# Weight products moved behind the scores' maximum, keys quantised on VectorE, and a half-filled last tile packed by heads

### Which function is being tuned?

```python
xq, xs = quant_act(query, 8)                 # scale = max|x| / 127 over the whole array
q, _ = quant_linear(xq, xs, wq, bq)          # the same for k and v
q, qs = quant_act(q, 8); k, ks_ = quant_act(k, 8); v, vs = quant_act(v, 8)
aw = jnp.einsum('ntd,nsd->nts', q * scaling, k)   # 16 heads of width 16
aw, aws = quant_act(aw, 8)
probs, ps = int_softmax(aw, aws, 8)          # integer exponential, then floor and sum
probs, ps = quant_act(probs, 8)
attn = jnp.einsum('nts,nsd->ntd', probs, v)
attn, as_ = quant_act(attn, 8)
out, _ = quant_linear(attn, as_, wo, bo)
# the block after it: y = x @ W.T + bias + (x @ la.T) @ lb.T, six such weights
# W = q / 7.5 - 1, times a scale for each group of 16
```

### What was edited?

Four things. Keys: ScalarE no longer turns them into rounded numbers; VectorE scales them to int16 and then masks them into the two bf16 copies, while ScalarE makes only the queries. Weights: products 1 and 2 leave the place ahead of the scores' peak, and all of 1 to 5 come after it, stored by ScalarE in turns 2 to 6 of the softmax loop. Values: their transposes use three PSUM banks without waiting for copies, and ScalarE copies them out after the loop. Last tile: its two positions hold heads 0 to 7 in partitions 0 to 63 and heads 8 to 15 in partitions 64 to 127, so that every operation on it has half the columns and TensorE half the products.

```diff
             for i, (a, n) in enumerate(HALVES):
-                dve.wait_ge(qk_biased.sem, qk_biased.done(2 * i + 1))
+                if i == 0:
+                    dve.wait_ge(qk_inv_ready.sem, qk_inv_ready.done(0))
+                nc.vector.tensor_scalar(k_whole[i][:, :, 0:n], l1_f[:, 2:4, a:a + n], small[:, 13:14], None, ALU.mult).then_inc(step.sem, step.one())
+                dve.wait_ge(step.sem, step.sofar())
                 for m in range(2):
-                    nc.vector.tensor_scalar(l1_kb[:, :, m, a:a + n], l1_f[:, 2:4, a:a + n], ROUND, odd_even[:, m:m + 1], ALU.subtract, ALU.mult)
-                nc.vector.tensor_scalar(l1_qb[:, :, a:a + n], l1_f[:, 0:2, a:a + n], ROUND, None, ALU.subtract).then_inc(qk_ready.sem, 1)
+                    nc.vector.tensor_scalar(l1_kb[:, :, m, a:a + n], k_whole[i][:, :, 0:n], odd_even[:, m:m + 1], None, ALU.mult)
+                dve.wait_ge(qk_biased.sem, qk_biased.done(i))
+                nc.vector.tensor_copy(l1_qb[:, :, a:a + n], q_whole[i][:, :, 0:n]).then_inc(qk_ready.sem, 1)
...
-            for a, n in HALVES:
-                for m in (1, 0):
-                    nc.scalar.activation(l1_f[:, 2 * m:2 * m + 2, a:a + n], l1_f[:, 2 * m:2 * m + 2, a:a + n], ACT.Identity,
-                                         bias=round_b[:, :], scale=small[:, 12 + m:13 + m]).then_inc(qk_biased.sem, 1)
+            for i, (a, n) in enumerate(HALVES):
+                nc.scalar.activation(q_whole[i][:, :, 0:n], l1_f[:, 0:2, a:a + n], ACT.Copy, scale=small[:, 12:13]).then_inc(qk_biased.sem, 1)
...
+        def heads(t):
+            return HEADS if t < NT - 1 else HEADS // 2
+
+        def places(t):
+            if t < NT - 1:
+                return [(c, s, 32 * s, c) for c in range(KD) for s in range(POS_TILE)]
+            return [(c, s, 64 * c + 32 * s, 0) for c in range(KD) for s in range(positions(t))]
...
             lora_product(pe, 0)
             pe.wait_ge(l1_s_ready.sem, l1_s_ready.done(NT - 1))
             lora_columns_tensor(pe)
-            lora_product(pe, 1)
-            lora_product(pe, 2)
             peak_tensor(pe, "scores", 2)
...
             lora_scalar(act, 0)
             lora_columns_scalar(act)
-            lora_scalar(act, 1)
-            lora_scalar(act, 2)
...
         def v_bank(i):
-            return psum[:, 7 - i % 2, :].bitcast(BF16).rearrange("p (t d) -> p t d", d=D)
+            return psum[:, [6, 2, 3][i], :].bitcast(BF16).rearrange("p (t d) -> p t d", d=D)
...
-                if 2 <= i < 5:
-                    lora_scalar(act, i + 1)
-                if 9 <= i < 12:
-                    n = min(4, NT - 4 * (i - 9))
-                    act.wait_ge(pv_v_turned.sem, pv_v_turned.done(i - 9))
-                    ...
+                if 2 <= i < 7:
+                    lora_scalar(act, i - 1)
+            act.wait_ge(pv_zeroed.sem, pv_zeroed.done(0))
+            for i in range(3):
+                n = min(4, NT - 4 * i)
+                act.wait_ge(pv_v_turned.sem, pv_v_turned.done(i))
+                ...
...
         def l1_pv_tensor(pe):
+            peak_tensor(pe, "probs", 1)
             pe.wait_ge(lora_stored.sem, lora_stored.done(2 * B * KD - 1))
             pe.wait_ge(pv_v_ready.sem, pv_v_ready.done(2))
-            peak_tensor(pe, "probs", 1)
...
         def lora_tensor(pe):
             pe.wait_ge(ffn_cols_ready.sem, ffn_cols_ready.done(0))
             nc.tensor.matmul(psum[:, 6, 0:4 * B * KD], ones, ffn_cols[:, :, :], start=True, stop=True).then_inc(ffn_cols_summed.sem, 1)
-            for i in range(3, 2 * B):
+            for i in range(1, 2 * B):
                 lora_product(pe, i)
```

More of the change, by code:

```diff
@@ L1701, in tower @@
         l1_kb = front[:, 1280:3840].bitcast(BF16).rearrange("p (c h n) -> p c h n", c=KD, h=2)
+        k_whole, q_whole = [[view(ring, 1024 + (2 * m + u) * 640, 640).bitcast(I16).rearrange("p (c n) -> p c n", c=KD) for u in range(2)] for m in range(2)]
         x_cand = sb("x_cand", [P, NT // 2])
@@ L1757, in l1_rows_vector @@
             peaked(4)
-            nc.vector.memset(l1_qb[:, :, TOKENS:PADDED], 0.0)
-            nc.vector.memset(l1_kb[:, :, :, TOKENS:PADDED], 0.0)
+            nc.vector.memset(sm_max[:, NT - 1, heads(NT - 1):HEADS], 0.0)
+            nc.vector.memset(sm_sum[:, NT - 1, heads(NT - 1):HEADS], 2.0 ** 20)
             dve.wait_ge(step.sem, step.sofar())
@@ L1858, in tower @@
         v_whole = l1_f[:, 3, :].bitcast(I16).rearrange("p (c n) -> p c n", c=KD)
+        def heads(t):
[4 more added lines that the diff above has]
+            return [(c, s, 64 * c + 32 * s, 0) for c in range(KD) for s in range(positions(t))]
         def score_banks(t):
-            return psum[:, 4 * (t % 2):4 * (t % 2) + 4, 0:P]
+            return psum[:, 4 * (t % 2):4 * (t % 2) + 4, 0:8 * heads(t)]
         def l1_score_vector(dve, step):
@@ L1865, in l1_score_vector @@
                 dve.wait_ge(l1_s_ready.sem, l1_s_ready.done(t))
-                nc.vector.tensor_reduce(sm_max[:, t, :], by_head(l1_s[:, t, :]), AX.X, ALU.max).then_inc(step.sem, step.one())
-                nc.vector.tensor_reduce(tile_peak[:, t:t + 1], l1_s[:, t, :], AX.X, ALU.max, apply_absolute_value=True).then_inc(l1_s_peaked.sem, 1)
+                nc.vector.tensor_reduce(sm_max[:, t, 0:heads(t)], by_head(l1_s[:, t, :], t), AX.X, ALU.max).then_inc(step.sem, step.one())
+                nc.vector.tensor_reduce(tile_peak[:, t:t + 1], l1_s[:, t, 0:heads(t) * IMAGES], AX.X, ALU.max, apply_absolute_value=True).then_inc(l1_s_peaked.sem, 1)
             dve.wait_ge(l1_s_peaked.sem, l1_s_peaked.done(NT - 1))
@@ L1881, in l1_score_tensor @@
                     pe.wait_ge(l1_s_ready.sem, l1_s_ready.done(t - 2))
[L1882 to L1888, removed]
+                for c, s, at, col in places(t):
+                    a = t * P + 32 * s
+                    for r in range(4):
+                        rows_r = slice(32 * r, 32 * r + 32)
+                        mm = nc.tensor.matmul(psum[at:at + 32, 4 * (t % 2) + r, col * 64:(col + 1) * 64],
+                                              l1_qb[rows_r, c, a:a + 32], l1_kb[rows_r, c, :, a:a + 32], start=True, stop=True)
                 mm.then_inc(l1_scored.sem, 1)
@@ L1899, in l1_score_scalar @@
                 act.wait_ge(l1_scored.sem, l1_scored.done(t))
-                nc.scalar.copy(l1_s[:, t, :].rearrange("p (c r x) -> p r c x", c=KD, r=4),
-                               score_banks(t).rearrange("p r (c x) -> p r c x", c=KD)).then_inc(l1_s_ready.sem, 1)
+                nc.scalar.copy(l1_s[:, t, 0:heads(t) * IMAGES].rearrange("p (c r x) -> p r c x", r=4, x=64),
+                               score_banks(t).rearrange("p r (c x) -> p r c x", x=64)).then_inc(l1_s_ready.sem, 1)
             lora_scalar(act, 0)
             lora_columns_scalar(act)
-            lora_scalar(act, 1)
-            lora_scalar(act, 2)
             act.wait_ge(v_inv_ready.sem, v_inv_ready.done(0))
@@ L1934, in tower @@
         pv_vb_ready, pv_v_turned, pv_v_ready = Count("pv_vb_ready", row_rstd, NT // 2), Count("pv_v_turned", l1_projected, 18), Count("pv_v_ready", l1_f_ready, 18)
-        sm_product, sm_doubled, sm_halved = Count("sm_product", qk_biased, 4), Count("sm_doubled", qk_ready, 2), Count("sm_halved", qk_inv_ready, 1)
+        sm_product, sm_doubled, sm_halved = Count("sm_product", qk_biased, 2), Count("sm_doubled", qk_ready, 2), Count("sm_halved", qk_inv_ready, 1)
         pv_scale_ready, pv_quant, pv_cast = Count("pv_scale_ready", row_ready, NT // 2), Count("pv_quant"), Count("pv_cast")
@@ L1943, in tower, with kept, by_head, over_keys @@
         C0 = 0.35815147
[L1945 to L1949, removed]
+        def kept(ap, t):
+            return ap[:, 0:heads(t) * IMAGES]
+        def by_head(ap, t):
+            return kept(ap, t).rearrange("p (g n) -> p g n", n=IMAGES)
+        def over_keys(ap, t):
+            return ap[:, t, 0:heads(t)].rearrange("p (g o) -> p g o", o=1).to_broadcast((P, heads(t), IMAGES))
         def l1_softmax_vector(dve, step):
@@ L1975, in shifted @@
                     dve.wait_ge(sm_whole.sem, sm_whole.done(t - 3))
-                nc.vector.scalar_tensor_tensor(by_head(sm_d[t % 3]), by_head(l1_s[:, t, :]), kq, over_keys(sm_shift[:, t, :]), ALU.mult, ALU.subtract).then_inc(sm_shifted.sem, 1)
+                nc.vector.scalar_tensor_tensor(by_head(sm_d[t % 3], t), by_head(l1_s[:, t, :], t), kq, over_keys(sm_shift, t), ALU.mult, ALU.subtract).then_inc(sm_shifted.sem, 1)
             shifted(0)
@@ L2006, in left_over @@
                     dve.wait_ge(sm_exp.sem, sm_exp.done(t - 3))
-                nc.vector.scalar_tensor_tensor(sm_r[t % 3], sm_v[t % 2], x0_neg, sm_d[t % 3], ALU.mult, ALU.add).then_inc(sm_left.sem, 1)
+                nc.vector.scalar_tensor_tensor(kept(sm_r[t % 3], t), kept(sm_v[t % 2], t), x0_neg, kept(sm_d[t % 3], t), ALU.mult, ALU.add).then_inc(sm_left.sem, 1)
             def exponential(t):
@@ L2012, in exponential @@
```

(54 more changed lines are left out.)

### Where does the old version spend its time?

The page is one execution under the profiler, slowest core; times in us unless marked ns, Lnnn a source line. Parts: engine busy times, 40 slices in busy tenths (PEclk is TensorE's granted clock), DMA queues, the critical chain, the costliest instruction groups (busy, mean ns, idle before and its releaser), DMA issues.

```text
span 504.1 us, 9608 instructions
## 1 busy us (share of the span) xinstructions
PE 396.7 (79%) x3584; PEld 285.0 (57%) x3584; DVE 308.7 (61%) x841; ACT 240.8 (48%) x508; POOL 153.7 (30%) x192
## 2 busy tenths in 40 slices
PE   5788877767698998999999974649931337799997
PEld 4566654555587874444466952234420235689996
DVE  2989878889573721222332276696899978446642
ACT  4345544456655411222221125961895867656561
POOL 4388773689611250000000361700100002214310
PEclk9999999899989998999999995755555558999999
DMA  8961111692007023011110144000000000000002
GB/s 257 381 222 18 20 24 26 248 427 82 3 0 280 25 90 115 22 42 44 43 42 22 52 125 204 1 4 0 1 0 0 3 4 2 0 1 1 1 22 78
DMA packets 18513, 36.95 MB, mean 73 GB/s; under 512 B 2424, under 2 KB 14916, under 8 KB 17060
## 3 DMA queue, kind: packets, MB, share of 16 engines
q1 hardware_dynamic: 17540, 33.85, 19.5%
q0 software_dynamic: 928, 2.49, 1.5%
HBM read 29.19 MB, written 5.90 MB: 70 GB/s over the span
## 4 chain that ended last, share of the span: by engine, by line
PE 50%; DVE 19%; ACT 11%; issue 9%; POOL 8%; DMA 2%; SPq 1%; DVEq 0%; ACTq 0%; POOLq 0%
PE psum L1404 9%; PE psum L1406 5%; PE psum L2533 5%; PE psum L2566 3%; PE psum L1036 2%; POOL front L1353 2%; POOL expert_rows L1346 2%; PE psum L2572 2%; PE psum L1444 2%; ACT experts L1836 2%; PE psum L2550 1%; PE psum L2399 1%; PE psum L2398 1%; PE psum L1461 1%; PE psum L908 1%
## 5 line engine op out<-in xcount | busy, mean ns | idle before, releaser
L1404 PE MATMUL psum<-experts,ring 128*64 x128 | 46.3, 505 | 0.6 <-ACT ring L1553 0.6
L1405 PE MATMUL psum<-experts,ring 128*64 128x512 f32 (+1 forms) x128 | 46.3, 505 | 0.0
L1353 POOL DMA_INDIRECT front<-expert_results,slot_of x10 | 9.9, 987 | 102.7 <-DMA expert_results<-ring 99.9
L1205 DVE TENSOR_TENSOR ring<-ring,psum 128x512 f32<-128x512 f32 x13 | 8.9, 688 | 50.4 <-PE psum L1405 34.2
L1444 PE MATMUL psum<-front,shared 128*128 128x256 f32 (+1 forms) x160 | 34.6, 370 | 0.0
L2533 PE MATMUL psum<-experts 128*128 128x256 f32 (+1 forms) x120 | 27.5, 372 | 4.6 <-ACT experts L2596 4.6
L1444 PEld LDWEIGHTS psum<-front,shared 128*128 128x128 f32 x160 | 29.2, 190 | 3.2
L1404 PEld LDWEIGHTS psum<-experts,ring 128*64 128x64 f32 x128 | 16.6, 140 | 22.3 <-issue 18.9
L654 PE MATMUL psum<-experts,ring 128*128 128x256 f32 x108 | 25.1, 382 | 3.5 <-DVE experts L508 1.5
L1406 PE MATMUL psum<-experts,ring 128*128 x80 | 27.7, 487 | 0.0
L2533 PEld LDWEIGHTS psum<-experts 128*128 128x128 f32 x120 | 21.8, 190 | 7.6 <-ACT experts L2596 5.4
(11 more groups left out here) (379 smaller groups left out, 1110.1 us busy)
## 6 DMA issues: line engine op xcount, KB each, us to landing
experts<-in_experts SPq DMA_DIRECT2D x8, 1536.0 KB, 12.8
experts<-in_x SPq DMA_DIRECT2D x9, 384.0 KB, 9.1
expert_rows<-zeros SPq DMA_DIRECT2D x1, 1664.0 KB, 14.3
ring<-expert_rows SPq DMA_DIRECT2D x26, 64.0 KB, 2.2
shared<-in_shared SPq DMA_DIRECT2D x1, 1536.0 KB, 17.4
experts<-in_ffn_q SPq DMA_DIRECT2D x1, 1536.0 KB, 6.3
experts<-in_ffn_s SPq DMA_DIRECT2D x1, 1536.0 KB, 9.6
experts<-in_pos_embed SPq DMA_DIRECT2D x1, 1152.0 KB, 10.7
```

Of the source, the lines that this page charges most:

```text
L1353: nc.gpsimd.indirect_dma_start(moved[0:n, t, :], None, ys_dram, bass.IndirectOffsetOnAxis(ap=slot_of[0:n, t:t + 1], axis=0)).then_inc(rows ...
L1404: nc.tensor.matmul(out[0:HALF, :], rows[:, 0:HALF], slot_w(t, block, k, n), **flags)
L1405: return nc.tensor.matmul(out[HALF:P, :], rows[:, HALF:P], own_w(t, block, k, n), **flags)
```

### How fast was the old version?

| what | measured |
|---|---|
| time, median of 3 (504.92 to 506.62) | 506.34 us |
| the profiled execution, time and span | 505.93 us, span 504.1 us |
| busy: TensorE, VectorE, ScalarE, GpSimd | 396.7, 308.7, 240.8, 153.7 us |
| granted clock of TensorE, 318 to 325 us | 0.97 |
| granted clock of TensorE, 325 to 412 us | 0.50 |
| granted clock of TensorE, 412 to 424 and 424 to 430 us | 0.66, 1.00 |
| 338.7 to 353.4 us (14.7 us): TensorE, VectorE, ScalarE busy | 14.70, 9.37, 2.82 us |
| 353.4 to 367 us (13.6 us): the same | 13.60, 12.78, 11.81 us |
| 367 to 388 us (21 us): the same | 2.93, 20.45, 15.84 us |
| value copies of ScalarE, L2109, near the loop's end | 1.04, 1.06, 0.64 us |
| a group of eight matmuls of the last block (L2533), full clock | 2.01 us |

### Did it help?

Faster: a run takes 1.5% less time than it did.

The changed kernel takes 498.19 us (median of 4, 497.26 to 499.84) against 506.21 us (median of 4, 504.92 to 506.62): ratio 0.9849, 95% interval 0.9815 to 0.9884. Timed again later, on another set of runs, it took 497.83 us against 505.56, ratio 0.9859 (0.9809 to 0.9909). The forecast was 498.5 us.

The account below looks back on a forecast made before the run. With TensorE at 0.50 of its clock, the stage was taken as bound in turn by VectorE, TensorE's weight products and the VectorE and ScalarE softmax loop. 8.4 - 1.6 + 1.0 = 7.8 us gained, so 498.5 us, range 495 to 502.

Parts of the forecast that it names:

- The peak: Scores' maximum: VectorE binds it instead of TensorE's queue; it arrives near 345.2 us, not 353.6, 8.4 us gained.
- the forecast's own terms: Keys: VectorE starts near 325.1 us; 0.84 us pass and three of about 0.4, twice, then 2.98 us peaks; maxima near 332.4.
- The arrival by the clock of the span: Scores' peak: forecast to arrive near 345.2 us, after ten maxima tiles at 1.19 us end near 343.8.
- The loop: Softmax loop: ScalarE stalls for product 5, costing about 3 us; the tail gives back 1.5 us; net loss 1.6 us.
- The probabilities' stage: Stage after the softmax loop: loses half a tile on every engine, about 1 us gained.
- The strongest way to a slower kernel that was named: Last stage: TensorE's clock stays at 0.50 for some 20 us, ScalarE stall whole: about 508.5 us; chance of slower 0.03.

### Why was the prediction right?

The main cause of the gain is that the maximum over the scores comes sooner. Before, it had to wait in TensorE's queue behind two weight products of 4.6 us each, and VectorE had to wait 3.27 us for ScalarE to quantise the keys. After, neither stands there, and the peak comes 21.88 us after the one of queries and keys instead of 30.14.

- **The peak, forecast 8.4 us sooner: 8.26.** The forecast took VectorE's passes one by one (3.5 us from the keys) and let VectorE's last maximum, not TensorE, release the peak. The maxima started 3.53 us sooner. Within that, small misses cancelled: VectorE's passes from int16 took 0.45 to 0.51 us each where the forecast had 0.4, it began 0.3 us sooner after the peak of queries and keys than assumed, and the forecast's own terms add up to 332.2 us where it wrote 332.4. With the keys alone given back to ScalarE the peak was 3.54 us later; with the two products alone put back ahead of it, 6.12 us later. With the last tile alone at full width it was 0.59 us later. The 8.26 us can also be added up from the kernel before: the two products moved away alone gave 4.20 us and left VectorE as the gate, and with VectorE the gate the keys' 3.5 us and the half tile's 0.6 us count in full. The arrival by the clock of the span, 346.5 us and not 345.2, is mostly the 1.17 us by which the part before ran later in that trace.
- **The loop, forecast 1.6 us longer: 1.65.** The forecast said that ScalarE would come to the last product 19 us after the peak and that product end at 23 us, so that the next tile comes about 3 us late, and that half a tile and the moved value copies would give back 1.5 us. The last product's store began 23.3 us after the peak, as forecast, but ScalarE stood twice and not once: 1.71 us for product 4 and then, having come 21.5 us after the peak, 1.75 us for product 5, together 3.46 us, on a TensorE at 0.50 of its clock. With the same five stores in later turns, nothing else changed, the loop fell from 33.26 to 30.01 us. The wait was the cause, not the amount of work. The value copies put back into the loop cost 0.87 us, the full last tile 1.06 us there, 1.9 us against the 1.5 forecast. The terms don't add up exactly: 3.25 less 1.93 is 1.3 us, and 1.65 was measured.
- **The move of the weights alone can't be told from nothing.** On the kernel before it gave ratio 1.0024 (0.9987 to 1.0061): 4.20 us less to the peak, 3.69 us more in the loop. In the company of the other parts it takes 6.12 us off the peak and adds 3.25 us to the loop, 2.9 us net. The sooner VectorE is done, the more of the 9.1 us the move takes off the peak, while its price in the loop stays.
- **The probabilities' stage, forecast 1 us shorter: 1.22 in the first trace, 0.46 in the second.** Here the size came out near, but the reason given, half a tile less on every engine, isn't what set it. The last matmuls of the stage stand behind a halt of TensorE that belongs to no tile. Such halts lie 127 matmuls apart, and they moved by 20, 45 and 71 matmuls when as many small ones whose result nobody reads were put ahead, with stretches of 22.7, 22.8 and 26.0 us. Otherwise the packed last tile, the last halt always at the same matmul, took 23.25 to 24.55 us in seven traces, and the unpacked one 22.83 to 24.65 us in four. These ranges overlap, so that the half tile saves 1 us here is not shown: the agreement of this term is luck.
- **A difference that the sum left out.** From the output's peak to the last block the changed kernel took 0.63 us more (0.30 in its second trace). The granted clock of TensorE rose from 0.50 to 1.00 8.6 us after that peak, against 6.8 us before, so more of the output projection ran at 1.2 GHz. It is no fixed price of the change: in six of the nine other traces of the changed kernel and its variants with the narrow last tile the clock rose 5.3 to 7.2 us after the peak, and the stretch was the 11.34 us of before; in the other three it rose 7.9 to 8.2 us after the peak, and the stretch was 11.64 to 11.78 us. The strongest way to a slower kernel that was named, the clock staying down in the last block, did not come: its stretch is 79.34 us against 79.35.

The terms as measured, -8.26, +1.65, -0.06, -1.22 and +0.63, make -7.26 us, and the whole kernel was 8.0 us faster by medians; the difference lies within what the part before the change varies from one execution to the next.

### What carries over to other kernels?

When work is moved out of one queue's way to a synchronising point, look for who reads its result next in program order. Here ScalarE read the last product in a turn that came too early, and giving the same reads to later turns took another 3.25 us off the loop. A move whose gain is cut short by a second gate may measure as nothing alone and as several us once that gate is gone, so try the parts together before dropping one. Compare stretches between fixed events when the part ahead of the change varies more than the change is worth.

### What was not expected of the hardware?

TensorE halted without any releaser in the stream of 32x32 matmuls of the probabilities' stage, successive halts 127 matmuls apart, for 0.41 to 2.70 us. The halts moved with the number of instructions ahead of them, and the instruction queue moved 5 packets and 0.08 MB in the 23 us of the stage. All 36 such halts in the fourteen traces ended 1.19 to 1.61 us after one of these packets had ended. The Trainium skill, page "Runtime: NRT & Kernel Launch", section "Instruction fetch mechanics", says that instructions are fetched in blocks of 16 KiB, 256 instructions. The trace agrees: 127 matmuls, a weight load beside each, and two instructions that wait for a semaphore, one for each tile begun on the way, are 256. It also says that fetching hides behind the time that dispatch takes; here the measurement differs, and decides: the other engines let a tile of 64 matmuls go every 1.73 us, so 127 in 3.43 us, and after a halt the next block began 3.45 to 4.54 us later. That the fetch is what TensorE waits for rests on the spacing, the shift and the constant time from packet to restart; its length was not varied by itself, and why the same program shows 0.95 us in one execution and 1.22 in the next at one place stays open.

TensorE's granted clock did not come back while it worked 24.75 of the 24.80 us from 345.2 to 370 us, nearly all of it on fp32 products (0.50 throughout). It did come back 5.3 to 8.6 us after the output's peak in the fourteen traces, and in two of them also for 3.4 us within the softmax loop, from 360.5 and 370.9 us on, while the bf16 transposes of the values ran, which began at 358.8 and 369.0 us.
